# Second experts stage: plain scatters into a cleared table, added to the residual at the end, in place of accumulating scatters

**Profiler page.** How to read it: one execution, slowest core, us unless ns; L and a number is a source line. 1 busy time by engine, 2 the same in 40 slices (tenths; PEclk the granted TensorE clock), 3 DMA queues, 4 the chain that set the end, 5 groups by cost and what they waited for, 6 DMA issues and landing times. The chain is left out here.

```text
span 961.0 us, 18196 instructions
## 1 busy us (share of the span) xinstructions
PE 692.8 (72%) x6284; PEld 491.0 (51%) x6285; DVE 536.2 (56%) x1378; ACT 381.5 (40%) x664; POOL 333.8 (35%) x406
## 2 busy tenths in 40 slices
PE   2699999838999996417777516989898851498760
PEld 2577787626777774403444314656565440365540
DVE  4777777437777863672333236788887468021110
ACT  2265665513555654204333202566665520232210
POOL 2322111033222200335677513222221012678765
PEclk9999999955999999558999955899999955699875
DMA  6700000000000000051111130000000015222332
GB/s 200 240 7 8 6 0 2 2 1 1 2 2 0 1 2 1 23 68 38 44 48 45 25 101 6 7 13 6 0 1 1 2 44 89 44 36 33 42 26 19
DMA packets 36434, 29.70 MB, mean 31 GB/s; under 512 B 5431, under 2 KB 31370, under 8 KB 36372
## 3 DMA queue, kind: packets, MB, share of 16 engines
q1 hardware_dynamic: 26772, 19.37, 8.3%
q0 software_dynamic: 9600, 9.50, 6.2%
HBM read 19.37 MB, written 10.52 MB: 31 GB/s over the span
## 5 line engine op out<-in xcount | busy, mean ns | idle before, releaser
L971 DVE TENSOR_REDUCE row_max<-W 128x4 f32<-128x512 f32 (+1 forms) x320 | 205.4, 684 | 74.3 <-PE W L1464 54.9
L749 ACT ACTIVATE PT<-ST 128x768 f32<-128x768 f32 (+1 forms) x192 | 161.9, 879 | 84.1 <-PE ST L1496 56.3
L1461 PE MATMUL W<-KS,QS 96*128 96x256 bf16 (+1 forms) x768 | 135.5, 271 | 22.9 <-DVE KS L963 7.1
L1461 PEld LDWEIGHTS W<-KS,QS 96*128 96x128 bf16 x768 | 73.3, 102 | 63.0 <-issue 15.7
L1492 PE MATMUL ST<-QS,KS 128*128 128x256 bf16 x384 | 103.1, 280 | 2.5 <-DVE QS L990 2.1
L1515 PE MATMUL OT<-PT,VA 128*32 128x256 f32 (+1 forms) x1536 | 89.4, 350 | 1.0 <-ACT PT L749 1.0
L1464 PE MATMUL W<-const_b 128*128 128x128 bf16 x512 | 85.4, 228 | 0.0
L523 POOL TENSOR_TENSOR qk_s<-qk_s,qk_t 128x256 f32<-128x256 f32 (+1 forms) x16 | 15.9, 995 | 183.6 <-DVE qk_t L936 183.6
L646 POOL DMA_INDIRECT out<-w_sb,to_row x40 | 62.6, 1565 | 20.3 <-issue 10.4
L1443 PE MATMUL W<-const_b,parts 128*96 128x128 bf16 x640 | 57.8, 238 | 12.9 <-POOL parts L543 9.0
L507 POOL TENSOR_TENSOR rstd<-var_eps,half_neg 128x2 f32<-128x2 f32 x24 | 16.9, 705 | 138.5 <-DVE var_eps L898 138.5
(11 more groups left out here) (248 smaller groups left out, 1428.0 us busy)
## 6 DMA issues: line engine op xcount, KB each, us to landing
token_rows<-rows SPq DMA_DIRECT2D x4, 1032.0 KB, 11.6
ctx<-in_ctx SPq DMA_DIRECT2D x16, 128.0 KB, 2.2
w_sb<-in_L_ffn_w SPq DMA_DIRECT2D x2, 1024.0 KB, 7.3
cf_sb<-in_L_ffn_c_fc SPq DMA_DIRECT2D x1, 2048.0 KB, 15.3
w_sb<-block_out SPq DMA_DIRECT2D x8, 256.0 KB, 4.6
out<-X SPq DMA_DIRECT2D x1, 1024.0 KB, 5.1
const_f<-const_c SPq DMA_DIRECT2D x1, 672.5 KB, 7.8
PT<-token_rows,in_from POOLq DMA_INDIRECT x40, 2.6
```

The source lines that it names most:

```text
L749: act.activation(PT[p % 4][:, :, 0:L.cols], ST[p % 2][:, :, 0:L.cols], ACT.Exp, scale=L.scale).then_inc(s["exp"], 1)
L971: dve.tensor_reduce(row_max[:, i, h:h + k], bank[:, 0:k * t].rearrange("p (h t) -> p h t", t=t), AX.X, ALU.max).then_inc(s["w_dve"], 1)
L1461: last = pe.matmul(bank[:, j * t:(j + 1) * t], QS[m.par][0:MROW, h // L.per_group, i * P:(i + 1) * P], KS[m.par][0:MROW, h, 0:t], start=Tr ...
```

**Timings so far.**

- measured time, median of 3: 960.97 us (960.18 to 963.61)
- span of the profiled execution, its own time: 961.0 us
- busy over the span: PE, DVE, ACT, POOL: 692.8, 536.2, 381.5, 333.8 us
- 835 to 865 us, two slices of 15 us: PE busy, matmul records, granted clock: 29.8 us, 126, 1.00
- 895 to 910 us: PE busy, matmul records, granted clock: 13.0 us, 42, 0.77
- landing of 2 x 1032 KB to `token_rows`: 11.4 us each, side by side
- landing of 1024 KB from X to `out`: 5.1 us
- landing of one 256 KB part of `block_out`, of one 128 KB context load: 4.6, 2.2 us
- scatter of the last stage, issue to landing: 3.3 us (median)
- scatter to `block_out`, issue to landing: 2.3 us (median)
- five transposes of gathered rows of the last expert (L1719) begin, its back transposes (L1753) begin: 912.17, 928.35 us
- waits of PE for gathered rows, 835 to 930 us: 8.9 us in 3 waits

**Reference program.**

```python
logits = xf @ w_g                                   # N = 2048 tokens, 8 experts
topv, topi = jax.lax.top_k(logits, TOP_K)           # TOP_K = 2
...
capacity = int(TOP_K * CAP_FACTOR * N / N_EXP)      # 640 places for each expert
...
mask = mask * (rank < capacity)                     # a (choice, token) past it is dropped
wts = jnp.sum(mask * probs[None], axis=-1)
...
h = gelu(einsum('ecd,edh->ech', exp_batches, c_fc))
exp_out = einsum('ech,ehd->ecd', h, c_proj)
out = einsum('nec,ecd->nd', cb, exp_out)            # weighted sum over the two choices
```

**Modification.** The second experts stage scatters without accumulation, into `block_out`, whose rows are one for each (choice, token). So no scatter waits for another, except that a `y_tok` buffer is reused two experts later; the wait on `added`, the first write of X to `out` and the two small DVE instructions that turned a (choice, token) row into a token row go away. Since dropped choices write no row, `block_out` is cleared: one DMA of 2 MB, issued by SP after the eight reads of experts stage 0 have landed and ahead of attention a1's first context loads. At the end the same eight reads and eight DVE adds as in experts stage 0 follow, and four DMAs of 256 KB write X to `out`.

```diff
...
@@ -399,9 +408,8 @@
         block_loaded = [sem(f"block_loaded{n}") for n in range(RING)]
         block_sent = [sem(f"block_sent{n}") for n in range(RING)]
         E = {k: sem(f"queue_{k}") for k in (
-            "base",
             "turned", "x", "up", "hid", "down",
-            "yT", "back", "y", "added")}
+            "yT", "back", "y", "stored")}
         queue_in = block_loaded[0:4]
         loads_before = 16 * BLOCKS // RING
 
@@ -440,10 +448,32 @@
 
                 sp.wait_ge(block_sent[n], 16 * BLOCKS // RING)
             for r in range(4):
-                for k in range(CHOICES):
-                    sp.dma_start(added[k][:, 4 * r:4 * r + 4, :],
-                                 block_out.rearrange("(k n p) d -> k p n d", k=CHOICES, p=P)[k, :, 4 * r:4 * r + 4, :])\
-                        .then_inc(back_in[r][0], 16)
+                fetch_back(sp, r)
+
+            for r in range(4):
+                sp.wait_ge(back_in[r][0], back_in[r][1] + 16 * CHOICES)
+            sp.dma_start(block_out.rearrange("(n p) d -> p n d", p=P), bcast(zero_row[:], 1, CHOICES * NT)).then_inc(cleared, 16)
+
+        def fetch_back(sp, r):
+            for k in range(CHOICES):
+                sp.dma_start(added[k][:, 4 * r:4 * r + 4, :],
+                             block_out.rearrange("(k n p) d -> k p n d", k=CHOICES, p=P)[k, :, 4 * r:4 * r + 4, :])\
+                    .then_inc(back_in[r][0], 16)
+
+        def queues_sp(sp):
+            store_rows(sp, 1)
+            for par in range(2):
+
+                sp.wait_ge(block_sent[par], loads_before + NE // 2 * QT * 16)
+            sp.wait_ge(E["y"], NE * QT)
+            for r in range(4):
+                fetch_back(sp, r)
+            for r in range(4):
+
+                sp.wait_ge(F["sum"], 4 * CHOICES + CHOICES * (r + 1))
+                sp.dma_start(out.rearrange("b (i p) d -> p (b i) d", p=P)[:, 4 * r:4 * r + 4, :], X[:, 4 * r:4 * r + 4, :])\
+                    .then_inc(E["stored"], 16)
+            sp.wait_ge(E["stored"], 4 * 16)
 
         INFO_STEPS = 2
 
@@ -487,9 +517,7 @@
                             sp.dma_start(ctx_sb[par][:], fill[bass.ds(2 * r + (2 + par), 1)].rearrange(
                                 "b p i d -> p (b i) d")).then_inc(s[f"ctx{par}"], 16)
 
-            sp.wait_ge(A["a1"]["d_dve"], B * LAYERS[2].empties("d", "dve"))
-            sp.dma_start(out.rearrange("b (i p) d -> p (b i) d", p=P), X[:]).then_inc(E["base"], 16)
-            store_rows(sp, 1)
+            queues_sp(sp)
 
 
         def attention_pool(pool, L):
...
@@ -633,31 +655,27 @@
             for e in range(ahead):
                 fetch(e)
 
-            pool.wait_ge(E["base"], 16)
+            pool.wait_ge(cleared, 16)
             for e in range(NE):
                 if e + ahead < NE:
                     fetch(e + ahead)
-                if e:
-
-                    pool.wait_ge(E["added"], e * QT * 16)
                 for q in range(QT):
                     n = e * QT + q
                     pool.wait_ge(E["y"], n + 1)
-                    pool.indirect_dma_start(out.rearrange("b s d -> (b s) d"),
-                                            bass.IndirectOffsetOnAxis(ap=to_row[:, n:n + 1], axis=0),
-                                            y_tok[e % 2][:, q, :], None, bounds_check=B * S - 1, oob_is_err=False,
-                                            compute_op=ALU.add).then_inc(E["added"], 16)
-            pool.wait_ge(E["added"], NE * QT * 16)
+                    pool.indirect_dma_start(block_out, bass.IndirectOffsetOnAxis(ap=to_row[:, n:n + 1], axis=0),
+                                            y_tok[e % 2][:, q, :], None, bounds_check=CHOICES * B * S - 1,
+                                            oob_is_err=False).then_inc(block_sent[e % 2], 16)
 
         @block.gpsimd
         def _(pool):
             pool.memset(half_neg[:], -0.5).then_inc(pool_ready, 1)
             pool.memset(eps_t[:], EPS).then_inc(pool_ready, 1)
+            pool.memset(zero_row[:], 0.0).then_inc(pool_ready, 1)
             pool.memset(ones_b[:], 1.0).then_inc(pool_ready, 1)
             for T in VA:
                 pool.memset(T[:], 0.0).then_inc(zeroed, 1)
             pool.memset(m_tok[:], 0.0).then_inc(zeroed, 1)
-            pool.wait_ge(pool_ready, 3)
+            pool.wait_ge(pool_ready, 4)
             pool.wait_ge(zeroed, 3)
             for T in VA:
 
@@ -1115,15 +1133,18 @@
             run_blocks(dve, (4, hidden), (6, weigh), (0, find))
 
             dve.wait_ge(merged, 4)
+            add_back(dve, 0)
+
+        def add_back(dve, n):
             for r in range(4):
                 tiles = slice(4 * r, 4 * r + 4)
                 back, before_it = back_in[r]
-                dve.wait_ge(back, before_it + 16 * CHOICES)
+                dve.wait_ge(back, before_it + 16 * CHOICES * (n + 1))
                 for k in range(CHOICES):
                     if k:
-                        dve.wait_ge(F["sum"], CHOICES * r + k)
+                        dve.wait_ge(F["sum"], 4 * CHOICES * n + CHOICES * r + k)
                     dve.tensor_tensor(X[:, tiles, :], X[:, tiles, :], added[k][:, tiles, :], ALU.add).then_inc(F["sum"], 1)
-            dve.wait_ge(F["sum"], 4 * CHOICES)
+            dve.wait_ge(F["sum"], 4 * CHOICES * (n + 1))
 
         def queues_dve(dve):
             for e in range(NE):
@@ -1140,11 +1161,12 @@
                 dve.wait_ge(E["back"], e + 1)
                 if e >= 2:
 
-                    dve.wait_ge(E["added"], (e - 1) * QT * 16)
+                    dve.wait_ge(block_sent[e % 2], loads_before + e // 2 * QT * 16)
                 for q in range(QT):
                     bank = W[q * P // 512][:, q * P % 512:q * P % 512 + P]
                     dve.tensor_scalar(y_tok[e % 2][:, q, :], bank, place[:, q, D:ROW], None, ALU.mult)\
                         .then_inc(E["y"], 1)
+            add_back(dve, 1)
 
         def gates(dve, n):
 
@@ -1211,10 +1233,6 @@
             then(dve.tensor_scalar(row_no[:], row_1[:], -1.0, 0.0, ALU.add, ALU.max))
             then(dve.tensor_copy(from_row[:], row_no[:]))
             then(dve.tensor_scalar(no_row[:], row_1[:], 0.0, float(NOWHERE), ALU.is_equal, ALU.mult))
-            if n:
-
-                then(dve.tensor_scalar(row_1[:], row_no[:], float(B * S), float(-B * S), ALU.is_ge, ALU.mult))
-                then(dve.tensor_tensor(row_no[:], row_no[:], row_1[:], ALU.add))
             then(dve.tensor_tensor(row_no[:], row_no[:], no_row[:], ALU.add))
             then(dve.tensor_copy(to_row[:], row_no[:]))
             dve.sem_inc(placed, 1)
...
```

More of the change, by code:

```diff
@@ L212, in run_blocks, with bcast @@
                 what(Block(0, b - lag))
+def bcast(ap, axis, n):
+    ap = ap.unsqueeze(axis)
+    shape = list(ap.shape)
+    shape[axis] = n
+    return ap.broadcast_to(shape)
 def program(nc, x, ctx_in, w_square, biases, g1, g2, w_down, w_qk, w_v, w_up, router, w1, w2, w3,
@@ L252, in program @@
         half_neg = sb("half_neg", [P, NT])
+        zero_row = sb("zero_row", [P, D])
         eps_t = sb("eps_t", [P, TPB])
@@ L368, in program @@
         zeroed = sem("zeroed")
+        cleared = sem("cleared")
         ksel_set = sem("ksel_set")
@@ L567, in view_qk @@
             return flat[:, 0:TPB * H * hd].rearrange("p (n d) -> p n d", d=hd)
[L569 to L573, removed]
         RMS_STEPS = 3, 9
@@ L1781, in _ @@
             pe.wait_ge(zeroed, 7)
-            pe.wait_ge(pool_ready, 3)
+            pe.wait_ge(pool_ready, 4)
             for n, L in enumerate(LAYERS):
```

**Predicted.** The prediction took POOL to bound the last stage. From 961.0 us it took off 28.3 for cheaper scatters without landing waits and added 14.6 for the tail and 6.5 for the clear: 953.8 us, range 947 to 962 us.

**Outcome.** New time over old: 0.984, so faster.

The changed kernel takes 945.98 us (median of 4 runs, 945.47 to 948.52), the kernel before 961.61 us (4 runs, 960.18 to 963.61). The ratio is 0.984 (95% interval 0.982 to 0.986), a gain of 15.6 us by the medians. The forecast was 954 us with a range of 947 to 962, so the kernel became faster, but by twice as much as forecast, and just outside the range. The profiled execution has a span of 944.3 us, 16.7 us less than before.

The account below looks back on a forecast made before the run.

Parts of the forecast that it names:

- What bounds the last stage: Last experts stage: POOL bounds it, 15.6 us an expert falling to 12.9 with plain scatters; last landing 28.3 us earlier.
- The clear in the middle: Before attention a1: first context loads queue behind the 2 MB clear, a1 starts 5 to 8 us late; 6.5 us taken.
- The tail: Kernel's end: eight reads and adds, 11.6 us, and a last 256 KB store, about 3 us, give back 14.6 us.
- The sum: Whole kernel: 961.0 - 28.3 + 14.6 + 6.5 = 953.8 us, predicted as 954 us.

**Why the forecast had the direction right and the gain only half as large as measured.**

The measured gain is 15.6 us (945.98 us against 961.61 us), the forecast one 7 us. Its main cause is that an accumulating scatter costs POOL 1.56 us to prepare and a plain one 0.99 us, in a stage that POOL bounds: with the accumulation alone put back, the changed kernel took 967.3 us, and with the accumulation alone left out of the kernel before (and with it a part of the sums) that one took 938.3 us. The forecast had this cause. What it had wrong is the end of the kernel: it kept 6.2 us there that had been the closing drain of POOL, and that disappeared behind the new reads and adds.

**What bounds the last stage: right.** The forecast read an expert's cost on POOL as five gathers and five scatters with 0.30 us between them, 15.6 us, against 10 us on PE. After the change POOL still issues nearly back to back; from the first scatter to the last it is 76.3 us, forecast were 76.8 (from 847.4 to 924.2, which is the forecast last landing at 926.5 less 2.3). Accumulating scatters took 104.1 us from first to last with the waits for another expert's landing and 98.4 us without, plain ones 80.7 us with these waits and 76.3 us without. So 22 to 23 of the 27.8 us are the instruction's own time and 4 to 6 us the waits. The 0.57 us by which the two kinds differ lie on POOL's own time, and a plain scatter lands some 2.2 us after its start, long after its 0.98 us are over. The Trainium skill, page "Perfetto Trace Analysis", section "DMA Instruction — SWDGE (GPSIMD)", says that the profiler ends such an instruction when the last descriptor is written, not when the data has moved; the traces agree.

**The clear in the middle: right, and somewhat too large in the sum.** Forecast was that the first context loads of the following attention queue behind the clear's 2 MB and arrive 5 to 8 us late, with 6.5 us in the sum. The first transpose of the context came 5.8 us late, and of that 4.8 us were left at the first scatter. With the clear issued behind the two context loads the transpose was back at 565.8 us and the kernel took 938.5 us. The clear was issued at 562.06 and landed 9.1 us later, at 571.2, and the 128 KB load issued 0.49 us behind it was there by 571.5, where such a load by itself lands in 2.2 us. The Trainium skill, page "DMA: Bandwidth & Descriptors", section "Queues, rings and completion order", has descriptors on a DMA engine consumed in ring order within one issuing engine's queue; the trace agrees. On the way the lateness changes: the last stage's first gather starts only 3.6 us later than before, where two small DVE instructions are gone (0.45 us), and the first scatter is 4.8 us late again. Between the two, PE got its full clock later. In the kernel before, three windows of 3 us from 829 us on; the third number from the end is the granted clock of TensorE (0.50 is 1.2 GHz, 1.00 is 2.4 GHz):

```profile
829.00:832.00 3.00, 2.15 (x7) 1.53 (x7) 0.00 (x0) 1.85 (x3) 2.39 (x3) 0.50 0.27 62
832.00:835.00 3.00, 3.00 (x8) 1.86 (x7) 0.00 (x0) 0.90 (x2) 2.10 (x3) 0.60 0.34 48
835.00:838.00 3.00, 3.00 (x13) 2.13 (x12) 0.00 (x0) 1.41 (x2) 2.38 (x3) 1.00 0.25 55
```

and in the changed kernel, whose first gather is 3.6 us later but whose clock reaches 1.00 some 6 us later:

```profile
835.00:838.00 3.00, 3.00 (x7) 1.80 (x7) 0.00 (x0) 1.48 (x2) 2.39 (x3) 0.50 0.40 55
838.00:841.00 3.00, 3.00 (x8) 1.92 (x7) 0.00 (x0) 0.70 (x1) 2.19 (x3) 0.57 0.22 55
841.00:844.00 3.00, 3.00 (x16) 2.24 (x15) 0.00 (x0) 0.96 (x2) 2.28 (x3) 1.00 0.35 44
```

This part of the lateness is not tied to the clear. From the first gather to the first scatter it is 27.5 us in the kernel before and 28.8 us after. It is also 28.7 us with the clear behind the context loads, and only 27.4 us with the clear ahead and the scatters accumulating into the table, a program that is the same as the changed one up to that scatter. Three traces with the clear ahead put the first scatter 4.8, 4.8 and 2.5 us later than in the kernel before. So the 1.7 us by which the sum was too large here are within what two executions differ by.

**The tail: the step that failed.** The forecast moved the last landing from 954.8 forward and put 14.6 us of reads, adds and a last store behind it. It thereby kept all that stood between the last landing and the end of the kernel before, 6.2 us, as if the new tail would have it too, and named nothing that filled it. Those 6.2 us were POOL's drain, 5.9 us long, which began when POOL's last wait was over. In the changed kernel POOL is done 15 us before the end, its drain (until 937.2) runs beside the adds (until 941.6), and the end follows 0.4 us after the last store. So the tail cost 6.3 us net, not 13.6. Of the 7.3 us between them 5.8 us are the drain: from the last landing to the end it is 0.4 us now, where the forecast kept 6.2. The other 1.5 us are reads and adds that took 10.8 us instead of 11.6 and a last store that was there in 2.4 us instead of 3. With POOL made to wait for the last store the drain was back on the path, 7.67 us long, and the kernel took 950.8 us instead of 946.0.

**The sum.** From the forecast of 953.8 us to the span of 944.3 us it is 9.5 us: 5.8 us of drain, 1.5 us in the rest of the tail, 1.7 us for the clear and 0.5 us in the stage. With the drain alone counted rightly the forecast would have been 948.0 us.

**What to carry to other kernels.**

Before a new tail is added to a kernel, name what fills the time between the last landing and the end of the span: where an engine's closing drain is it, a tail on other engines hides it instead of adding to it, and a needless last wait on that engine puts it back (a drain of 7.7 us here, and 4.8 us of the kernel's time by the medians). In a stage bound by the engine that issues indirect DMAs, count that engine's time for each kind of scatter first and the waits for landings second (22 us against 4 to 6 us here). A bulk transfer that nobody needs soon goes behind the small loads that the next stage needs at once (about 5 us at that place here).

**What the runs showed of the hardware that was not expected.**

- POOL's closing drain took 5.91 us in the kernel before, whose last DMAs are accumulating scatters, and 7.67 us with plain ones, both in the run with plain scatters alone and in that in which POOL waited for the last store. In the latter it was that long though the last scatter had been issued 16 us earlier, and SP's took 0.01 us. The accumulating scatters into the cleared table fit as well: there the drain ended at 958.2, some 6 us after the last of them had left POOL at 952.2. What it does in that time, and why it depends on the kind of scatter, stays open; no run here took it apart.
- An accumulating scatter of 128 rows of 512 bytes takes POOL 1.56 us, a plain one 0.99 us, whether the destination is the output or the table.
- Landing waits show more in POOL's idle time once the scatters are cheap: 4.3 us with accumulating ones, 5.7 us with plain ones. What the last stage was shorter by without them went the other way, 5.7 us with accumulating ones and 4.4 us with plain ones. So the idle time put down to a wait is not the price of the wait.
